# Segment maxima of a graph attention kernel: scanning the scores in PSUM instead of in a copy in SBUF

## The chip, the cores and the metric

One core of one Trainium2 chip. The metric is the device time of one execution in microseconds, taken as the median of several runs. Times of instructions come from one further execution that the hardware profiler recorded.

## What is computed

A layer of graph attention followed by a routed feed-forward layer, over 3125 nodes of 256 features and 50000 edges that are sorted by destination in the inputs and regrouped by source node in the kernel.

```python
qe = q[s] * SCALE + (edge_attr @ Wq_rpe + bq_rpe)      # s: source node, 16 heads of 8
ke = k[t] + (edge_attr @ Wk_rpe + bk_rpe)              # t: other node
compat = einsum('ehd,ehd->eh', qe, ke)
m = segment_max(compat, s); ex = exp(compat - m[s])
attn = ex / (segment_sum(ex, s)[s] + EPS)
out = segment_sum(v[t] * attn[..., None], s)           # then x + out, LayerNorm, routed FFN
```

The change lies in the line with `segment_max` and the exponential behind it.

## The kernel before, in words

Three stages run one after the other: `order_edges` sorts the edges into buckets by source node and writes one record for each edge, `attend` does the attention, `feed_forward` the rest. The change touches `attend` alone.

`attend` goes through the edge slots in 28 chunks (NSC) of 16 tiles of 128 edges. A chunk is done in 4 steps (b = 0 to 3), a batch of 4 tiles in each. Every engine has its own program, written out by hand in the same frame (`all_steps`): a few unrolled steps, a loop whose body holds three chunks (RING = 3 buffers), and unrolled steps at the end. The engines meet only through semaphores, and each does its instructions strictly in the order written. In one step they work on different batches: TensorE prepares the batch after the current one and sums a batch that is seven behind.

GpSimd gathers the key and value rows of each tile (L851, 16 indirect DMAs a chunk, through the indices in the records). SyncE loads the records of a chunk (L827) once an earlier chunk's scores are done, and the queries (L819). TensorE builds keys and queries in PSUM (L1180, L1184, L1198), transposes one-hot matrices into `ps_rows` (L1155) and attribute columns into the same bank (L1172), and sums weighted values into `ps_z` (L1125). ScalarE copies those transposes out (`node_rows` L891, `attr_rows` L909), copies the keys (L914) and makes the one-hot matrices (L898, L917). VectorE multiplies keys by queries (L1073), reduces to scores (L1088), weighs the values (L1058) and adds the sums into `acc` (L1051).

The segment maxima of chunk m are made while the next chunk runs. The 2048 edges of a chunk are 8 parts (PARTS) of W = 256 consecutive edges; with 16 heads that is 128 rows of 256 scores. The scans run as minima of negated scores. All of it uses one PSUM bank, `P_max` (`ps_max` in the profile), of 512 columns:

- step b = 0, TensorE: the scores are transposed into columns 0 to 255 of `P_max` (L1136), and the differences of neighbouring source numbers go into columns 256 to 511 (L1138, L1140). Then come the transposes of L1155, two sums (L1125) and the transposes of L1172, which wait for `node_rows` since they write the bank that ScalarE copies from.
- step b = 0, ScalarE: it waits for L1140, copies the scores to `scores` in SBUF (L876, `score_rows`), writes `changes` as the absolute differences times a huge number (L877), copies a row of a small table (`pen`, L881), and only then `node_rows` (L891) and the distances of the next batch (L898).
- step b = 0, VectorE: forward scan (L988) and backward scan (L992) of each row, `end_values` (L996).
- step b = 1: a matmul gathers the values at the ends of the parts into columns 0 to 15 of `P_max` (L1148); two scans of 8 elements chain them over the parts (L1002, L1003); after a few small operations a matmul spreads the carried values back over the 128 rows, columns 16 to 31 (L1160). With these VectorE makes `carry` (L1012, L1014), repeats the two scans with it (L1016, L1018) and subtracts (L1021); all that stands in its queue ahead of the reduction L1088 and of an addition into `acc` (L1051).
- step b = 1 and 2: exponential on ScalarE (L933), transposes back (L1166), and a matmul (L1144, step 3) for the factor that rescales a node which began in an earlier chunk.

The seam matmuls write over the scores that lie in `P_max`; the copy in SBUF is what L1016 and L1021 still read. In VectorE's step 1 the order is: addition of the first half of a batch (L1051), `carries` (L1002 to L1008), product (L1073), weighing (L1058), `full_maxima` (L1012 to L1023), reduction (L1088), addition of the second half (L1051). TensorE's next sums (L1125, step 2) wait until a `ps_z` bank has been added.

Of the kernel before, what the change touches and what calls it, by code (L numbers as in the profile page):

```python
# [8 lines left out]
ALU = mybir.AluOpType  # L9
ACT = mybir.ActivationFunctionType  # L10
# [6 lines left out]
HEADS, QK = 16, 128  # L17
# [8 lines left out]
BIG = 2.0**100  # L26
# [17 lines left out]
PARTS = 8  # L44
# [598 lines left out]
def attend(nc, c, records, kv_rows):  # L643
# [7 lines left out]
    with ExitStack() as ctx:  # L651
        def sb(name, shape, dt=F32):
            return ctx.enter_context(nc.sbuf_tensor(name, shape, dt))
# [22 lines left out]
        score = sb("score", [128, RING, PT, PARTS, HEADS])  # L676
        src_wide = sb("src_wide", [128, PT, PARTS, HEADS])
        W = PT * 128
        scores = sb("score_rows", [128, W])
        changes = sb("changes", [128, W + 1])  # L680
        run = sb("run", [128, 4, W])
        ends = sb("part_ends", [HEADS, NPART, 2])
# [3 lines left out]
        pen = sb("chain_pen", [HEADS, 3, PARTS])  # L686
        head_of = sb("head_of", [128, HEADS])
# [171 lines left out]
        def _(act):  # L859
# [9 lines left out]
            def step(n, cyc, p, b):  # L869
                m = n - 1  # L870

                if b == 0 and exists(m, NSC):

                    act.wait_ge(rows_transposed, m + 3)
                    act.wait_ge(shifted_ready, m + 1)
                    nc.scalar.activation(scores[:], P_max[:, 0:W], ACT.Copy)  # L876
                    nc.scalar.activation(changes[:, 1:W], P_max[:, W + 1:2 * W], ACT.Abs, scale=BIG).then_inc(rows_ready, 1)  # L877
                    act.wait_ge(table_step, 9)
                    if not isinstance(m, int) or m > 0:
                        act.wait_ge(max_step, m * MAX_STEPS - 6)  # L880
                    nc.scalar.activation(pen[:], table[:, bass.ds(m, 1)].rearrange("h a t k -> h (a t) k"), ACT.Copy).then_inc(pen_ready, 1)  # L881
# [56 lines left out]
        def _(dve):  # L938
# [22 lines left out]
            def counted(ins):  # L961
                ins.then_inc(max_step, 1)
# [22 lines left out]

            def scan_forward(m):
                dve.wait_ge(rows_ready, m + 1)
                counted(nc.vector.tensor_tensor_scan(run[:, 0], changes[:, 0:W], scores[:], BIG, ALU.add, ALU.min))  # L988

            def scan_backward(m):  # L990
                after(m, 1)
# [6 lines left out]
            def carries(m):  # L998
                dve.wait_ge(ends_gathered, m + 1)
                dve.wait_ge(pen_ready, m + 1)  # L1000
                after(m, 3)
                counted(nc.vector.tensor_tensor_scan(chain_f[:, 1:PARTS + 1], pen[:, 0], P_max[0:HEADS, PARTS:2 * PARTS], chain_f[:, 0:1], ALU.add, ALU.min))  # L1002
                counted(nc.vector.tensor_tensor_scan(chain_b[:, ::-1], pen[:, 1, ::-1], P_max[0:HEADS, 0:PARTS][:, ::-1], BIG, ALU.add, ALU.min))  # L1003
                after(m, 5)
                counted(nc.vector.tensor_tensor(carry_heads[:, 0], chain_f[:, 0:PARTS], pen[:, 2], ALU.add))
                counted(nc.vector.tensor_tensor(carry_heads[:, 1, 0:PARTS - 1], chain_b[:, 1:PARTS], pen[:, 2, 1:PARTS], ALU.add))
                after(m, 6)
                counted(nc.vector.tensor_copy(chain_f[:, 0:1], chain_f[:, PARTS:PARTS + 1]))  # L1008

            def full_maxima(m):  # L1010
                dve.wait_ge(carry_spread, m + 1)
                counted(nc.vector.tensor_tensor(carry_parts[:], part_of[:], P_max[:, 2 * PARTS:4 * PARTS].rearrange("p (j k) -> p j k", k=PARTS), ALU.mult))  # L1012
                after(m, 9)
                counted(nc.vector.tensor_reduce(carry[:], carry_parts[:], AX.X, ALU.add))  # L1014
                after(m, 10)
                counted(nc.vector.tensor_tensor_scan(run[:, 2], changes[:, 0:W], scores[:], carry[:, 0:1], ALU.add, ALU.min))  # L1016
                after(m, 11)
                counted(nc.vector.tensor_tensor_scan(run[:, 3, ::-1], changes[:, W:0:-1], run[:, 2, ::-1], carry[:, 1:2], ALU.add, ALU.min))  # L1018
                after(m, 12)
                dve.wait_ge(exp_ready, m + 1)  # L1020
                nc.vector.tensor_tensor(shifted[:, 0:W], scores[:], run[:, 3], ALU.subtract)  # L1021

                nc.vector.tensor_tensor(shifted[0:HEADS, W:W + 1], carry[0:HEADS, 0:1], run[0:HEADS, 3, 0:1], ALU.subtract).then_inc(shifted_ready, 1)  # L1023

# [79 lines left out]
        def _(pe):  # L1104
# [7 lines left out]
            def step(n, cyc, p, b):  # L1112
# [32 lines left out]
                if b == 1 and exists(m, NSC):  # L1145
                    pe.wait_ge(max_step, m * MAX_STEPS + 3)
                    pe.wait_ge(rows_ready, m + 1)
                    nc.tensor.matmul(P_max[0:HEADS, 0:2 * PARTS], head_of[:], end_values[:].rearrange("p j k -> p (j k)"), start=True, stop=True).then_inc(ends_gathered, 1)  # L1148
                B, g, rg, pg, bb = batch(n, cyc, p, b, 1)
                A, ga, ra, pa, ba = batch(n, cyc, p, b, 2)  # L1150
                if exists(B):
# [5 lines left out]
                sums(range(0, 1))  # L1157
                if b == 1 and exists(m, NSC):
                    pe.wait_ge(max_step, m * MAX_STEPS + 7)
                    nc.tensor.matmul(P_max[:, 2 * PARTS:4 * PARTS], heads_wide[:].rearrange("h k g -> h (k g)"), carry_heads[:].rearrange("h j k -> h (j k)"), start=True, stop=True).then_inc(carry_spread, 1)  # L1160
                if b == 2 and exists(m, NSC):
                    pe.wait_ge(exp_ready, m + 2)
                    pe.wait_ge(weighted_ready, m * NBATCH + RING * NBATCH)
# [387 lines left out]
```

## Time and profile before

| what | value |
|---|---|
| median of 3 runs | 1480.19 us (1479.39 to 1480.23) |
| the profiled execution: its own time | 1482.75 us |
| its span in the trace | 1480.7 us |
| mean granted TensorE clock | 0.82 of full |
| busy: TensorE, VectorE, GpSimd, ScalarE | 1219.5, 1054.3, 831.7, 672.6 us |

The span is the time from the first to the last instruction of the trace. PE is TensorE's matmuls, PEld its weight loads, which overlap them; DVE is VectorE, ACT ScalarE, POOL GpSimd, SP SyncE. A busy time counts the engine's own instructions without waits. Ends of matmuls are modelled, so distances between starts of groups are the safer measure. An arrow `<-` between engines names what ended a wait. The attention stage lies between about 611 and 1262 us; the feed-forward stage follows.

### The profile page before, as it was taken

How to read it: one execution, taken by the hardware profiler on the slowest of the kernel's cores; microseconds unless marked ns; L12 is line 12 of the kernel's file. 1: busy time of each engine (PE TensorE's matmuls, PEld its weight loads, DVE VectorE, ACT ScalarE, POOL GpSimd, SP SyncE). 2: the span in 40 equal slices, each digit the busy share in tenths (PEclk: the TensorE clock that was granted, in tenths of full speed). 3: DMA queues.
4: the chain of work that ended last, by engine and by line, in shares of the span. 5: the costliest groups of instructions: out<-in, count | busy, mean ns of one | idle time of the engine just before them, and what ended most of it. 6: DMA issues, size and time to landing. Idle time of an engine off the chain costs nothing. (4 is left out here: it accounts for less than half of the span.)

```text
span 1480.7 us, 30895 instructions
## 1 busy us (share of the span) xinstructions
PE 1219.5 (82%) x8159; PEld 972.1 (66%) x8159; DVE 1054.3 (71%) x2962; ACT 672.6 (45%) x1738; POOL 831.7 (56%) x858
## 2 busy tenths in 40 slices
PE   6277887778778777379999999999999987489997
PEld 5266665666666666157777777777777765367776
DVE  9365665666566656347888888888888867788993
ACT  0032222222222222257777777777777752233332
POOL 0057777777777777576767777677777740000000
PEclk9975555555555565569999999999999999699999
DMA  9301101110111011567767778777777792400002
GB/s 206 98 22 35 34 29 33 35 34 29 33 34 34 29 33 35 146 184 191 210 200 215 206 208 211 197 217 209 211 212 209 178 138 26 151 16 30 0 0 87
DMA packets 150313, 163.05 MB, mean 110 GB/s; under 512 B 77734, under 2 KB 126966, under 8 KB 150022
## 3 DMA queue, kind: packets, MB, share of 16 engines
q0 software_dynamic: 41216, 100.18, 25.9%
q1 hardware_dynamic: 105326, 58.39, 14.5%
q10 hardware_dynamic: 3736, 4.06, 1.1%
q8 instruction: 16, 0.26, 0.1%
q14 instruction: 19, 0.16, 0.0%
HBM read 118.59 MB, written 23.43 MB: 96 GB/s over the span
## 5 line engine op out<-in xcount | busy, mean ns | idle before, releaser
L851 POOL DMA_INDIRECT kv<-kv_rows,rec x448 | 434.2, 969 | 183.3 <-issue 142.5
L432 POOL DMA_INDIRECT edge_records<-record,slot x392 | 394.2, 1006 | 136.3 <-issue 128.3
L1125 PE MATMUL ps_z<-weighted,onehot 128*128 128x272 f32 x896 | 252.9, 407 | 25.2 <-DVE acc L1051 25.1
L1125 PEld LDWEIGHTS ps_z<-weighted,onehot 128*128 128x128 f32 x896 | 163.8, 193 | 55.4 <-DVE acc L1051 25.9
L624 PEld LDWEIGHTS ps_a<-running,low_rows 128*128 128x128 f32 x784 | 148.3, 286 | 33.9 <-issue 33.9
L624 PE MATMUL ps_a<-running,low_rows 128*128 128x25 f32 x784 | 146.1, 345 | 9.7 <-issue 9.6
L898 ACT ACTIVATE distance<-iota_row,rec 128x128 f32<-128x128 f32 x448 | 141.8, 390 | 4.6 <-DMA rec<-edge_records 4.6
L1058 DVE TENSOR_TENSOR weighted<-kv,ps_weights 128x1024 f32<-128x1024 f32 x112 | 135.7, 1212 | 6.9 <-ACT weights L904 6.9
L614 PE MATMUL ps_a<-ident_bf,low_b 128*128 128x128 bf16 x392 | 93.7, 287 | 48.8 <-DVE same_before L537 48.8
L1184 PE MATMUL ps_qk<-kv,ident 128*128 128x256 f32 x448 | 121.5, 395 | 10.6 <-DMA kv<-kv_rows,rec 10.6
L1051 DVE TENSOR_TENSOR acc<-acc,ps_z 128x272 f32 x224 | 96.1, 429 | 36.8 <-PE ps_z L1125 17.8
L1073 DVE TENSOR_TENSOR product<-keys,ps_qk 128x512 f32<-128x512 f32 x112 | 76.8, 686 | 63.4 <-PE ps_qk L1198 47.2
L537 DVE SCALAR_TENSOR_TENSOR same_before<-ps_a,src_f,below 128x128 f32<-128x128 f32 x392 | 113.1, 345 | 0.0
L456 ACT ACTIVATE record<-attr_sb 128x432 bf16 (+1 forms) x49 | 27.6, 562 | 185.2 <-SPq L409 185.2
L1198 PEld LDWEIGHTS ps_qk<-q_pair,node_rows 128*128 128x128 bf16 x1344 | 80.9, 100 | 40.3 <-issue 39.9
L1198 PE MATMUL ps_qk<-q_pair,node_rows 128*128 128x128 bf16 x1344 | 97.3, 224 | 5.4 <-ACT keys L914 5.4
L914 ACT ACTIVATE keys<-ps_qk 128x512 f32<-128x512 f32 x112 | 66.9, 597 | 70.6 <-PE ps_qk L1184 69.8
L1494 PE MATMUL ps_h<-ff_normed_t,w_sb 128*128 (+1 forms) x320 | 92.7, 453 | 4.4 <-DMA b_sb<-in_L_ffn_b_dram 3.7
L601 PE MATMUL ps_a<-ident_bf,low_hot_b 128*128 128x128 bf16 x392 | 47.9, 297 | 57.1 <-DVE high_hot_b L513 57.1
L615 PE MATMUL ps_a<-ident_bf,whole_b 128*128 128x128 bf16 x392 | 93.6, 281 | 0.0
L1184 PEld LDWEIGHTS ps_qk<-kv,ident 128*128 128x128 f32 x448 | 79.0, 197 | 20.8 <-DMA kv<-kv_rows,rec 12.7
L635 PE MATMUL ps_a<-wqkv_sb,normed_t 128*128 128x512 f32 x100 | 80.5, 952 | 11.8 <-ACT normed_t L470 11.8
(221 smaller groups left out, 2265.4 us busy)
## 6 DMA issues: line engine op xcount, KB each, us to landing
q_pair<-q_sb SPq DMA_DIRECT2D x224, 96.0 KB
rec<-edge_records SPq DMA_DIRECT2D x28, 480.0 KB, 5.7
kv<-kv_rows,rec POOLq DMA_INDIRECT x448
edge_records<-record,slot POOLq DMA_INDIRECT x392, 2.2
kv_rows<-kv_out SPq DMA_DIRECT2D x25, 192.0 KB
x_sb<-in_x_dram ACTq DMA_DIRECT2D x1, 3072.0 KB
attr_sb<-in_edge_attr_dram SPq DMA_DIRECT2D x1, 2646.0 KB
x_again<-in_x_dram SPq DMA_DIRECT2D x4, 640.0 KB, 4.5
```

What stands on the lines that cost most here:

```text
L432: nc.gpsimd.indirect_dma_start(out=records, out_offset=bass.IndirectOffsetOnAxis(ap=slot[:, u, k:k + 1], axis=0), in_=record[:, u, k, :], ...
L537: last = nc.vector.scalar_tensor_tensor(same_before[:, k], S0[k // 4][0:EP, (k % 4) * EP:(k % 4 + 1) * EP], src_f[:, bass.ds(n * HALF + k, ...
L614: nc.tensor.matmul(to, low_b[:, bass.ds(n * HALF + k, 1)].broadcast_to([EP, 128]), ident_b[:], start=True, stop=False)
L615: last = nc.tensor.matmul(to, whole_b[:, bass.ds(n * HALF + k, 1)].broadcast_to([EP, 128]), ident_b[:], start=False, stop=True)
L624: last = nc.tensor.matmul(L0[0:EP, k * NB:(k + 1) * NB], low_rows[:, u, k], before, start=True, stop=True)
L851: nc.gpsimd.indirect_dma_start(out=kv[:, u, t, :], out_offset=None, in_=kv_rows, in_offset=bass.IndirectOffsetOnAxis(ap=rec[:, u, t, DST:D ...
L898: last = nc.scalar.activation(distance[:, t], iota[:, 0:BN], ACT.Abs, scale=-1.0, bias=rec[:, pa, ba * BATCH + t, LOW:LOW + 1])
L1051: nc.vector.tensor_tensor(a, a, bank(pz, bz, k), ALU.add).then_inc(added, 2)
L1058: nc.vector.tensor_tensor(weighted[:, bv % 2, :, :, 0:HEAD_V], kv[:, pv, tiles, QK:KV].rearrange("p t (h d) -> p t h d", d=HEAD_V), P_weig ...
L1125: last = nc.tensor.matmul(bank(pz, bz, k), onehot[:, pz, bz * BATCH + 2 * k + t], weighted[:, bz % 2, 2 * k + t].rearrange("p h d -> p (h ...
L1184: last = nc.tensor.matmul(side(1, slice(2 * i, 2 * i + 2)), ident[:], kv[:, pg, bb * BATCH + 2 * i:bb * BATCH + 2 * i + 2, 0:QK], start=Fa ...
L1198: last = nc.tensor.matmul(side(0)[:, k], node_rows[:, bb % 2, k * 128:(k + 1) * 128], q[:, j], start=False, stop=j == 2, skip_group_check= ...
```

## The change

The buffer `scores` and ScalarE's copy into it go. The first scan, the third scan and the subtraction read columns 0 to 255 of `P_max`. The two seam matmuls write columns 256 to 287, where the differences of the source numbers stood, which are in `changes` by then; three VectorE operations read the seam values there. All semaphore waits stay as they are.

```diff
@@ -676,7 +676,6 @@
         score = sb("score", [128, RING, PT, PARTS, HEADS])
         src_wide = sb("src_wide", [128, PT, PARTS, HEADS])
         W = PT * 128
-        scores = sb("score_rows", [128, W])
         changes = sb("changes", [128, W + 1])
         run = sb("run", [128, 4, W])
         ends = sb("part_ends", [HEADS, NPART, 2])
@@ -873,7 +872,6 @@
 
                     act.wait_ge(rows_transposed, m + 3)
                     act.wait_ge(shifted_ready, m + 1)
-                    nc.scalar.activation(scores[:], P_max[:, 0:W], ACT.Copy)
                     nc.scalar.activation(changes[:, 1:W], P_max[:, W + 1:2 * W], ACT.Abs, scale=BIG).then_inc(rows_ready, 1)
                     act.wait_ge(table_step, 9)
                     if not isinstance(m, int) or m > 0:
@@ -985,7 +983,7 @@
 
             def scan_forward(m):
                 dve.wait_ge(rows_ready, m + 1)
-                counted(nc.vector.tensor_tensor_scan(run[:, 0], changes[:, 0:W], scores[:], BIG, ALU.add, ALU.min))
+                counted(nc.vector.tensor_tensor_scan(run[:, 0], changes[:, 0:W], P_max[:, 0:W], BIG, ALU.add, ALU.min))
 
             def scan_backward(m):
                 after(m, 1)
@@ -999,8 +997,8 @@
                 dve.wait_ge(ends_gathered, m + 1)
                 dve.wait_ge(pen_ready, m + 1)
                 after(m, 3)
-                counted(nc.vector.tensor_tensor_scan(chain_f[:, 1:PARTS + 1], pen[:, 0], P_max[0:HEADS, PARTS:2 * PARTS], chain_f[:, 0:1], ALU.add, ALU.min))
-                counted(nc.vector.tensor_tensor_scan(chain_b[:, ::-1], pen[:, 1, ::-1], P_max[0:HEADS, 0:PARTS][:, ::-1], BIG, ALU.add, ALU.min))
+                counted(nc.vector.tensor_tensor_scan(chain_f[:, 1:PARTS + 1], pen[:, 0], P_max[0:HEADS, W + PARTS:W + 2 * PARTS], chain_f[:, 0:1], ALU.add, ALU.min))
+                counted(nc.vector.tensor_tensor_scan(chain_b[:, ::-1], pen[:, 1, ::-1], P_max[0:HEADS, W:W + PARTS][:, ::-1], BIG, ALU.add, ALU.min))
                 after(m, 5)
                 counted(nc.vector.tensor_tensor(carry_heads[:, 0], chain_f[:, 0:PARTS], pen[:, 2], ALU.add))
                 counted(nc.vector.tensor_tensor(carry_heads[:, 1, 0:PARTS - 1], chain_b[:, 1:PARTS], pen[:, 2, 1:PARTS], ALU.add))
@@ -1009,16 +1007,16 @@
 
             def full_maxima(m):
                 dve.wait_ge(carry_spread, m + 1)
-                counted(nc.vector.tensor_tensor(carry_parts[:], part_of[:], P_max[:, 2 * PARTS:4 * PARTS].rearrange("p (j k) -> p j k", k=PARTS), ALU.mult))
+                counted(nc.vector.tensor_tensor(carry_parts[:], part_of[:], P_max[:, W + 2 * PARTS:W + 4 * PARTS].rearrange("p (j k) -> p j k", k=PARTS), ALU.mult))
                 after(m, 9)
                 counted(nc.vector.tensor_reduce(carry[:], carry_parts[:], AX.X, ALU.add))
                 after(m, 10)
-                counted(nc.vector.tensor_tensor_scan(run[:, 2], changes[:, 0:W], scores[:], carry[:, 0:1], ALU.add, ALU.min))
+                counted(nc.vector.tensor_tensor_scan(run[:, 2], changes[:, 0:W], P_max[:, 0:W], carry[:, 0:1], ALU.add, ALU.min))
                 after(m, 11)
                 counted(nc.vector.tensor_tensor_scan(run[:, 3, ::-1], changes[:, W:0:-1], run[:, 2, ::-1], carry[:, 1:2], ALU.add, ALU.min))
                 after(m, 12)
                 dve.wait_ge(exp_ready, m + 1)
-                nc.vector.tensor_tensor(shifted[:, 0:W], scores[:], run[:, 3], ALU.subtract)
+                nc.vector.tensor_tensor(shifted[:, 0:W], P_max[:, 0:W], run[:, 3], ALU.subtract)
 
                 nc.vector.tensor_tensor(shifted[0:HEADS, W:W + 1], carry[0:HEADS, 0:1], run[0:HEADS, 3, 0:1], ALU.subtract).then_inc(shifted_ready, 1)
 
@@ -1145,7 +1143,7 @@
                 if b == 1 and exists(m, NSC):
                     pe.wait_ge(max_step, m * MAX_STEPS + 3)
                     pe.wait_ge(rows_ready, m + 1)
-                    nc.tensor.matmul(P_max[0:HEADS, 0:2 * PARTS], head_of[:], end_values[:].rearrange("p j k -> p (j k)"), start=True, stop=True).then_inc(ends_gathered, 1)
+                    nc.tensor.matmul(P_max[0:HEADS, W:W + 2 * PARTS], head_of[:], end_values[:].rearrange("p j k -> p (j k)"), start=True, stop=True).then_inc(ends_gathered, 1)
                 B, g, rg, pg, bb = batch(n, cyc, p, b, 1)
                 A, ga, ra, pa, ba = batch(n, cyc, p, b, 2)
                 if exists(B):
@@ -1157,7 +1155,7 @@
                 sums(range(0, 1))
                 if b == 1 and exists(m, NSC):
                     pe.wait_ge(max_step, m * MAX_STEPS + 7)
-                    nc.tensor.matmul(P_max[:, 2 * PARTS:4 * PARTS], heads_wide[:].rearrange("h k g -> h (k g)"), carry_heads[:].rearrange("h j k -> h (j k)"), start=True, stop=True).then_inc(carry_spread, 1)
+                    nc.tensor.matmul(P_max[:, W + 2 * PARTS:W + 4 * PARTS], heads_wide[:].rearrange("h k g -> h (k g)"), carry_heads[:].rearrange("h j k -> h (j k)"), start=True, stop=True).then_inc(carry_spread, 1)
                 if b == 2 and exists(m, NSC):
                     pe.wait_ge(exp_ready, m + 2)
                     pe.wait_ge(weighted_ready, m * NBATCH + RING * NBATCH)
```

## Rows read from the trace of the kernel before

**Rows 1.** Busy line: engine, busy us (share of span) xinstructions
```profile
PE 1219.5 (82%) x8159; PEld 972.1 (66%) x8159; DVE 1054.3 (71%) x2962; ACT 672.6 (45%) x1738; POOL 831.7 (56%) x858
```

**Rows 2.** Windows: us, each engine's busy us (instructions), PEclk, DMA share, GB/s
```profile
690.00:1190.00 500.00, 475.68 (x3783) 381.40 (x3781) 414.51 (x872) 383.97 (x1015) 363.64 (x375) 1.00 0.77 206
1190.00:1262.00 72.00, 55.23 (x309) 40.88 (x307) 47.99 (x99) 25.44 (x70) 15.24 (x16) 0.91 0.51 71
```

**Rows 3.** Waits, 690 to 1190: waiter <- releaser: total us, times, longest
```profile
PE ps_z L1125 <- DVE acc L1051: 20.8, 23, 1.0
...
DVE chain_f L1002 <- PE ps_max L1148: 15.0, 23, 0.8
...
PEld ps_rows L1172 <- ACT node_rows L891: 13.1, 23, 0.6
```

**Rows 4.** Timeline of ScalarE, third and twenty-fifth chunk: start us, length us
```profile
696.41 0.38 ACT L876 ACTIVATE score_rows<-ps_max 128x256 f32<-128x256 f32 x1 [1.09 <-PE ps_max L1140]
...
1163.20 0.39 ACT L876 ACTIVATE score_rows<-ps_max 128x256 f32<-128x256 f32 x1 [1.10 <-PE ps_max L1140]
```

**Rows 5.** Timeline, last step of a chunk and first of the next
```profile
903.29 1.14 PE L1125 MATMUL ps_z<-weighted,onehot 128*128 128x272 f32 x4
...
904.30 0.40 PE L1172 MATMUL ps_rows<-ident_b,rec 128*114 128x128 bf16 x4
...
908.12 0.39 PE L1140 MATMUL ps_max<-last_first,src_wide 128*128 128x128 f32 x2
...
908.55 0.39 ACT L876 ACTIVATE score_rows<-ps_max 128x256 f32<-128x256 f32 x1 [1.10 <-PE ps_max L1140]
908.57 1.14 PE L1125 MATMUL ps_z<-weighted,onehot 128*128 128x272 f32 x4
908.83 0.38 ACT L877 ACTIVATE changes<-ps_max 128x255 f32<-128x255 f32 x1
...
909.20 0.57 ACT L891 ACTIVATE node_rows<-ps_rows 128x512 bf16<-128x512 bf16 x1
...
909.82 0.43 PE L1172 MATMUL ps_rows<-ident_b,rec 128*114 128x128 bf16 x4
```

**Rows 6.** Timeline, TensorE: the first chunk, and a loop trip's first
```profile
656.12 0.40 PE L1172 MATMUL ps_rows<-ident_b,rec 128*114 128x128 bf16 x4 [1.10 <-ACT node_rows L891]
...
929.87 1.14 PE L1125 MATMUL ps_z<-weighted,onehot 128*128 128x272 f32 x4
...
931.20 0.43 PE L1172 MATMUL ps_rows<-ident_b,rec 128*114 128x128 bf16 x4 [0.20 <-ACT node_rows L891]
```

**Rows 7.** Timeline, second step of the chunk that starts at 907 us
```profile
913.52 0.22 DVE L1002 TENSOR_TENSOR_SCAN chain_f<-chain_pen,chain_f,ps_max 16x8 f32<-16x8 f32 x1 [0.61 <-PE ps_max L1148]
...
918.94 0.42 DVE L1051 TENSOR_TENSOR acc<-acc,ps_z 128x272 f32 x1
...
919.41 1.19 PE L1125 MATMUL ps_z<-weighted,onehot 128*128 128x272 f32 x4 [0.90 <-DVE acc L1051]
```

**Rows 8.** Line groups, whole span: busy us, mean ns | idle before
```profile
L1051 DVE TENSOR_TENSOR acc<-acc,ps_z 128x272 f32 x224 | 96.1, 429 | 36.8 <-PE ps_z L1125 17.8 <-DVE acc L1051 13.7 <-DVE acc L1037 1.6
...
L1016 DVE TENSOR_TENSOR_SCAN run<-changes,carry,score_rows 128x256 f32<-128x256 f32 x28 | 21.0, 751 | 1.0
...
L992 DVE TENSOR_TENSOR_SCAN run<-changes,run 128x256 f32<-128x256 f32 x28 | 19.1, 681 | 0.0
...
L1021 DVE TENSOR_TENSOR shifted<-score_rows,run 128x256 f32<-128x256 f32 x28 | 11.9, 425 | 1.0
...
L996 DVE TENSOR_TENSOR end_values<-part_of,run 128x16 f32<-128x16 f32 x28 | 4.9, 175 | 1.0
...
L1012 DVE TENSOR_TENSOR carry_parts<-part_of,ps_max 128x16 f32<-128x16 f32 x28 | 4.6, 165 | 0.0
```

**Rows 9.** Line groups, GpSimd's gathers, 690 to 1190 us
```profile
L851 POOL DMA_INDIRECT kv<-kv_rows,rec x375 | 363.7, 970 | 134.6 <-issue 113.2 <-DMA rec<-edge_records 18.7 <-DVE weighted L1058 2.7
```

**Rows 10.** DMA issues, 1180 to 1205: KB each, us to landing
```profile
rec<-edge_records SPq DMA_DIRECT2D x1, 480.0 KB, 18.4
```

## The prediction, made before the changed kernel ran

> **What bounds the kernel now.** I read the page first. Its busy line has TensorE ahead with 82% of the span, VectorE behind it with 71%, ScalarE with 45% [rows 1]. Those are averages over three stages, so the windows come next. The edit lies in the attention stage alone, and there, from 690 to 1190 us, TensorE is busy for 475.7 of 500 us at a granted clock of 1.00, the 2.4 GHz level; VectorE reaches 414.5, ScalarE 384.0, GpSimd 363.6 [rows 2]. So TensorE is the pace of the loop, and the loop can be shortened only where TensorE stands still. From 1190 us the loop runs empty, and TensorE is busy for 55 of 72 us.
>
> The waits of 690 to 1190 us name the places where it stands still [rows 3]. Each occurs once in a chunk, 23 or 24 times. First, TensorE waits 20.8 us in all (0.90 a chunk) for VectorE's addition into `acc` (L1051). Second, its weight loads wait 13.1 us in all (0.57 a chunk) for ScalarE's `node_rows` (L891) ahead of the transposes of L1172. The chunk that this makes is 21.22 us long: ScalarE's copy starts at 696.41 in the third chunk and at 1163.20 in the twenty-fifth, 22 chunks later [rows 4].
>
> The timeline shows the second wait [rows 5]. In a step without it (the last step of a chunk, at 903 us) the transposes of L1172 start 1.01 us after the group of L1125 ahead of them. In the first step of the next chunk it is 1.25 us, from 908.57 to 909.82. What holds TensorE there is a chain on ScalarE that cannot start before the rows stand in PSUM: the last matmul of L1140 ends at 908.51, the copy of the scores (L876) starts at 908.55, the absolute values (L877) 0.28 us later, then a small copy and `node_rows`, which ends at 909.77. So 0.24 us of this chunk is TensorE waiting, and the first link of the chain is the copy that the change removes. In the first step of each trip of the three-chunk loop the distance is 1.33 us, a stall of 0.32 [rows 6].
>
> **The removed copy.** It takes 0.39 us, but ScalarE starts the next instruction 0.28 us after it [rows 5]; that is what `changes`, `pen`, `node_rows` and all behind them come earlier. ScalarE itself has room, so its busy time is worth nothing, only the stall is. A stall of 0.24 goes whole, one of 0.32 loses 0.28. Of the 24 chunks from 675 to 1164 us, 16 have the short form and 8 the long one (the second, fifth and so on): 16 x 0.24 + 8 x 0.28 = 6.1 us. In the first chunk TensorE stands still for 1.10 us at the same place [rows 6], and 0.28 of it goes. Sum 6.4 us. The three chunks of the emptying loop I count at nothing: TensorE waits there for gathered rows and for VectorE.
>
> Does the 0.24 survive to the next chunk? The next thing that TensorE waits for is the addition of L1051 in the second step, and VectorE's work up to it starts with the seam scan of L1002, which itself sits idle for 0.61 us until TensorE's seam matmul L1148 [rows 7] (15.0 us over 23 chunks [rows 3]). TensorE arrives there 0.24 to 0.28 earlier, VectorE still has a third of a microsecond to spare, and everything behind moves with it: the 0.90 stays 0.90 and the chunk gets shorter. What becomes late next at L1172 is nothing: ScalarE and TensorE come out nearly even there.
>
> **The scores read from PSUM.** Three VectorE instructions of each chunk change their source: the first scan (L988), the third (L1016) and the subtraction (L1021). L988 lies ahead of that idle time, so up to 0.3 us more or less costs nothing. L1016 and L1021 lie in the unbroken VectorE stretch from L1002 (913.52) to the addition at 918.94 that TensorE waits for at 919.41 [rows 7]; what they gain or lose goes straight into the chunk. No row of before shows a scan of 256 elements out of PSUM. The nearest rows are pairs of one shape: 128x16 elementwise with both inputs in SBUF takes 175 ns (L996), with one in PSUM 165 (L1012) [rows 8]. For long rows, 256 elements from SBUF take 425 (L1021) and 16 take 175, 1.04 ns an element; 272 from SBUF would be 442, and L1051, with one input in PSUM, takes 429. So a PSUM operand gives back 10 to 13 ns here. From above, the largest difference between two scans of one size in these rows is 70 ns (L992 against L1016, which starts from a value for each partition); I take that as the upper end of the price, and 13 ns gained as the lower. I take a gain of 10 ns, by the pair nearest in form: 2 x 0.010 x 24 = 0.5 us.
>
> The Trainium skill, page "VectorE: DVE Perf Modes", section "The TRN2 errata — SBUF-src ops pay a fixed extra latency per instruction", speaks against the change: its table has a fixed part of 58 cycles for VectorE from SBUF and 120 from PSUM, which I estimate at 65 ns more per instruction at the 0.96 GHz that the page gives. By that the two instructions would cost 3.1 us over 24 chunks and the sum would be 3.3 us faster instead of 6.9. The rows of this case speak the other way for elementwise work, and none speaks for scans.
>
> **The seam values' new place.** L1148 and L1160 write the same shapes into other columns of the same bank, and three VectorE instructions read them there: no cost, nothing moved. Their semaphores stay, and no wait is added on any engine. What overwrites the scores is now the small matmul of L1144 and the next chunk's transposes, both far behind the subtraction. No DMA is added or moved.
>
> **Who could take the pace.** GpSimd needs 363.7 + 113.2 us for 375 gathers, 1.27 each, 20.35 for the 16 of a chunk [rows 9]; the rest of 21.22 it waits, mostly for records. A chunk of 20.95 leaves it 0.6. No wait of TensorE for gathered rows stands among the waits of this stretch.
>
> **The sum.** 6.4 + 0.5 = 6.9 us. The profiled execution has a span of 1480.7 and a time of 1482.75; minus 6.9 that is 1475.9. It lies 2.6 above the median of 1480.19, so for the median I predict 1473.3, 0.47% faster. A change within 0.2%, 3 us, cannot be told from none.
>
> **Rivals.**
> A fixed price for PSUM (0.11): each scan and subtraction becomes longer by up to the 70 ns bound. Two of them in the stretch behind L1002 give 0.14 a chunk back, 3.4 of the 6.4: 1477.2. For it is that no row shows such a scan; against it are L1012 and L1051 [rows 8]. The page named above is this rival's rule, and its own figure would give 1476.9.
>
> The end of the loop swallows it (0.13): the last chunk's record load takes 18.4 us to land [rows 10], and everything behind waits for it. If its landing is set by the transfers queued and not by its issue, the last chunk starts when it does now, and the time is 1480.2. Against it: the gathers that fill the queues are issued by the same loop and come earlier too; for it: the DMA engines are busy for 0.77 of the loop already [rows 2].
>
> Slower (0.05): PSUM delivers scan elements at a lower rate. One more slot of 1.04 ns an element is 0.27 us on each of L1016 and L1021, 0.53 a chunk in the stretch that TensorE waits for, 12.8 us in all: 1480.2 - 6.4 + 12.8 = 1486.6. It decides from 0.27 a chunk, where the copy's gain is used up. Against it: L1051 reads 272 elements from PSUM at the rate of SBUF, and a scan takes its elements at half that rate.
>
> The copy was not what held TensorE (in none of the three, 0.04): `node_rows` would then stay put, and the time with it. The chain on ScalarE is back to back, which speaks against it.
>
> **How the numbers follow.** The forecast has 0.67. Its own spread: if the copy's whole 0.28 counted in every chunk and the PSUM operand gave 13 ns, the gain would be 25 x 0.28 + 2 x 0.013 x 24 = 7.6 us; the three chunks of the emptying loop, which I count at nothing, could add 0.28 each; and the landing of the last record load, 18.4 us that nothing fixes, I let move by one more microsecond. That reaches 1470.5. Upwards the range goes past the PSUM price into the swallowed gain, to 1479.5, so that about 2 in 10 is left outside. Faster by over 0.2%: the forecast and most of the PSUM price, 0.76. Within 0.2%: the swallowed gain, the copy that held nothing, the rest of the price, 0.19. Slower: 0.05.
>
> **What would show it.** In the profile after: no L876; L891 ends some 0.28 us sooner after L1140; L1172 starts 1.0 us behind L1125 in the first step as elsewhere, and its wait for `node_rows` is gone; the chunk is 20.95 us; TensorE's 0.90 for `acc` stays; L1016 takes 740 ns, L1021 415, L988 no longer than now; the last record load lands about 6 us earlier. A chunk of 21.1 with L1016 near 820 would be the PSUM price; a chunk of 20.95 with an unmoved end the DMA rival; L1016 above 1 us the slower one. I am wrong if TensorE's wait moves from L1172 to another line of the first step, or if the 0.90 grows by what L1172 loses.

## The result, and the profile after

The changed kernel takes 1473.48 us (median of 7 runs, 1466.89 to 1476.86), the kernel before 1480.19 us (7 runs, 1479.39 to 1481.11) beside it: a ratio of 0.9951 with a 95% interval of 0.9932 to 0.9971, so 0.5% faster. The profiled execution took 1468.01 us with a span of 1466.1. Its lines are numbered one to two lower: L875 is the absolute values, L889 `node_rows`, L986 and L1014 the scans that read PSUM, L1019 the subtraction, L1049 the addition, L1123 the sums, L1170 the transposes that waited.

The windows over the loop (columns as in [rows 2]) have TensorE at the same clock and busier in the same 500 us:

```profile
690.00:1190.00 500.00, 477.90 (x3803) 385.25 (x3803) 418.90 (x882) 380.68 (x998) 359.04 (x375) 1.00 0.77 209
```

The waits of 690 to 1190 us, of which [rows 3] are the ones before:

```profile
PE ps_z L1123 <- DVE acc L1049: 20.7, 23, 1.0
...
DVE chain_f L1000 <- PE ps_max L1146: 8.7, 23, 0.6
...
PEld ps_rows L1170 <- ACT node_rows L889: 7.1, 23, 0.4
```

TensorE's weight loads wait 7.1 us for `node_rows` where they waited 13.1, 0.31 a chunk for 0.57, so this wait has shrunk and is not gone; the wait for the addition into `acc` is as it was; and the idle time of VectorE ahead of the seam scan has shrunk from 15.0 to 8.7 us, by the 0.27 a chunk that TensorE comes earlier. The chunk, from the start of the absolute values in the third and in the twenty-fifth chunk (ScalarE's timeline, against [rows 4]):

```profile
692.06 0.38 ACT L875 ACTIVATE changes<-ps_max 128x255 f32<-128x255 f32 x1 [1.10 <-PE ps_max L1138]
...
1152.89 0.39 ACT L875 ACTIVATE changes<-ps_max 128x255 f32<-128x255 f32 x1 [1.09 <-PE ps_max L1138]
```

460.83 us over 22 chunks, 20.95 each against 21.22. The place itself, in the timeline of the same chunk as [rows 5] and [rows 7]:

```profile
896.24 1.14 PE L1123 MATMUL ps_z<-weighted,onehot 128*128 128x272 f32 x4
...
897.24 0.40 PE L1170 MATMUL ps_rows<-ident_b,rec 128*114 128x128 bf16 x4
...
901.06 0.39 PE L1138 MATMUL ps_max<-last_first,src_wide 128*128 128x128 f32 x2
...
901.48 0.39 ACT L875 ACTIVATE changes<-ps_max 128x255 f32<-128x255 f32 x1 [1.09 <-PE ps_max L1138]
901.51 1.14 PE L1123 MATMUL ps_z<-weighted,onehot 128*128 128x272 f32 x4
...
901.88 0.57 ACT L889 ACTIVATE node_rows<-ps_rows 128x512 bf16<-128x512 bf16 x1
...
902.50 0.43 PE L1170 MATMUL ps_rows<-ident_b,rec 128*114 128x128 bf16 x4
...
906.20 0.22 DVE L1000 TENSOR_TENSOR_SCAN chain_f<-chain_pen,chain_f,ps_max 16x8 f32<-16x8 f32 x1 [0.36 <-PE ps_max L1146]
...
912.07 1.18 PE L1123 MATMUL ps_z<-weighted,onehot 128*128 128x272 f32 x4 [0.89 <-DVE acc L1049]
```

L1138 ends at 901.45, and the absolute values start at once in the copy's place; `node_rows` ends 1.00 us behind L1138 (901.88 + 0.57), where it was 1.26. L1170 starts 0.99 us behind the sums in the first step, where the last step before it has 1.00. TensorE's 0.89 us for the addition is there as before.

TensorE changes its work 35 times in a chunk. Taking the distance from each such start to the next, as a mean over 23 chunks of the loop, 33 of the 35 agree between the two traces to 2 ns. The sums ahead of the transposes go from 1.281 to 1.019 us, and the stretch with the wait for the addition from 1.292 to 1.287. Nothing else in the chunk moved.

The instructions that changed their source (line groups, as in [rows 8]):

```profile
L1014 DVE TENSOR_TENSOR_SCAN run<-changes,carry,ps_max 128x256 f32<-128x256 f32 x28 | 20.9, 747 | 1.0
...
L986 DVE TENSOR_TENSOR_SCAN run<-changes,ps_max 128x256 f32<-128x256 f32 x28 | 19.0, 680 | 1.4 <-ACT changes L875 1.4
...
L1019 DVE TENSOR_TENSOR shifted<-ps_max,run 128x256 f32<-128x256 f32 x28 | 11.9, 425 | 1.0
...
L1010 DVE TENSOR_TENSOR carry_parts<-part_of,ps_max 128x16 f32<-128x16 f32 x28 | 4.6, 165 | 0.0
```

The third scan takes 747 ns for 751, the subtraction 425 for 425. The first scan takes 680 ns on the mean where it took 690 (medians 679 and 685); its line before was:

```profile
L988 DVE TENSOR_TENSOR_SCAN run<-changes,score_rows 128x256 f32<-128x256 f32 x28 | 19.3, 690 | 1.7 <-ACT changes L877 1.7
```

The elementwise 128x16 from PSUM (L1010) is what it was.

Not all of the profiled execution's 14.6 us is the change. From the start of the transposed scores (L1136 before, L1134 after) in the second chunk to that in the twenty-sixth it is 509.18 us before and 502.66 after, 6.5 us. The rest lies ahead of the second chunk, 4.1 us, and behind the twenty-sixth, 3.9 us, where the experiments had to tell whether the change has a part in it.

### The profile page after: what moved, and what is told of

Same layout as the page of the kernel before. It is cut to its first block and busy times, and to the rows that moved or that the text cites. A ratio compares the mean times of both kernels' runs of the same rounds, so it can differ in the third digit from the quotient of the medians.

```text
span 1466.1 us, 30867 instructions
## 1 busy us (share of the span) xinstructions
PE 1211.5 (83%) x8159; PEld 967.4 (66%) x8159; DVE 1053.4 (72%) x2962; ACT 665.4 (45%) x1710; POOL 828.1 (56%) x858
## 5 line engine op out<-in xcount | busy, mean ns | idle before, releaser
L850 POOL DMA_INDIRECT kv<-kv_rows,rec x448 | 429.7, 959 | 174.8 <-issue 144.4
L1123 PE MATMUL ps_z<-weighted,onehot 128*128 128x272 f32 x896 | 252.0, 406 | 25.0 <-DVE acc L1049 25.0
L1123 PEld LDWEIGHTS ps_z<-weighted,onehot 128*128 128x128 f32 x896 | 163.4, 193 | 54.9 <-DVE acc L1049 25.8
L1049 DVE TENSOR_TENSOR acc<-acc,ps_z 128x272 f32 x224 | 96.1, 429 | 37.2 <-PE ps_z L1123 25.5
L1071 DVE TENSOR_TENSOR product<-keys,ps_qk 128x512 f32<-128x512 f32 x112 | 76.8, 686 | 60.6 <-PE ps_qk L1196 48.8
L635 PE MATMUL ps_a<-wqkv_sb,normed_t 128*128 128x512 f32 x100 | 84.3, 993 | 11.8 <-ACT normed_t L470 11.8
L1182 PEld LDWEIGHTS ps_qk<-kv,ident 128*128 128x128 f32 x448 | 78.6, 196 | 20.9 <-DMA kv<-kv_rows,rec 12.9
```

The source lines that it names most:

```text
L850: nc.gpsimd.indirect_dma_start(out=kv[:, u, t, :], out_offset=None, in_=kv_rows, in_offset=bass.IndirectOffsetOnAxis(ap=rec[:, u, t, DST:D ...
L1049: nc.vector.tensor_tensor(a, a, bank(pz, bz, k), ALU.add).then_inc(added, 2)
L1123: last = nc.tensor.matmul(bank(pz, bz, k), onehot[:, pz, bz * BATCH + 2 * k + t], weighted[:, bz % 2, 2 * k + t].rearrange("p h d -> p (h ...
L1182: last = nc.tensor.matmul(side(1, slice(2 * i, 2 * i + 2)), ident[:], kv[:, pg, bb * BATCH + 2 * i:bb * BATCH + 2 * i + 2, 0:QK], start=Fa ...
```

## The experiments

The measure that tells the experiments apart best is the loop, 24 chunks, worked out from each trace as just said; it agrees between two executions of one kernel to 0.05 us, where whole times of one kernel spread over some 10 us.

| kernel | median us | ratio to before, 95% | 24 chunks | one chunk |
|---|---|---|---|---|
| before, two profiles | 1480.2; again 1479.70 | 0.9998 (0.9982 to 1.0014) | 509.18; 509.13 | 21.22 |
| changed, two profiles | 1473.48; again 1474.88 | 0.9951; 0.9947 (0.9924 to 0.9970) | 502.66; 502.70 | 20.94 |
| changed, copy put back | 1483.66 | 1.0014 (0.9999 to 1.0029) | 508.80 | 21.20 |
| before, copy moved back | 1474.56 | 0.9943 (0.9921 to 0.9964) | 503.02 | 20.96 |
| before, copy twice | 1486.51 | 1.0047 (1.0028 to 1.0066) | 515.63 | 21.48 |
| before, addition first | 1469.70 | 0.9929 (0.9904 to 0.9954) | 498.94 | 20.79 |
| changed, addition first | 1462.69 | 0.9868 (0.9844 to 0.9892) | 492.23 | 20.51 |
| changed, addition earlier | 1459.94 | 0.9863 (0.9834 to 0.9892) | 488.74 | 20.36 |

A ratio is against the kernel before on the same chip: its median was 1480.18 us beside the copy twice, the addition earlier, the addition first in the kernel before and that kernel's second run, and 1482.33 beside the four others (the first run of the changed kernel is the one of the section above).

### The copy alone, without its reader

```diff
 # the changed kernel
+        scores = sb("score_rows", [128, W])
...
                     act.wait_ge(shifted_ready, m + 1)
+                    nc.scalar.activation(scores[:], P_max[:, 0:W], ACT.Copy)
                     nc.scalar.activation(changes[:, 1:W], P_max[:, W + 1:2 * W], ACT.Abs, scale=BIG)...
```

> The changed kernel with ScalarE's copy of the scores put back in its old place; nothing reads it, the scans still read PSUM. Theory (the gain is the copy's 0.28 us in the chain on ScalarE that TensorE waits for, and PSUM is read at no price): the stall ahead of the attribute transposes in the first step is back (1.25 us behind the sums instead of 1.0), the chunk is 21.2 us, between the 2nd and the 26th chunk some 509 us as before the change, and the time is within 1 us of the kernel before. Rival (the gain lies in VectorE's reads from PSUM): the chunk stays at 20.95 and the time near 1473.

The loop is back at 508.80 us, and the time at that of the kernel before within its interval: 1.3 us above it, where within 1 us was expected. The waits of 690 to 1190 us show the wait ahead of the transposes as before the change, 13.2 us, and the line groups show that the scans read PSUM meanwhile:

```profile
PE ps_z L1125 <- DVE acc L1051: 20.4, 23, 0.9
...
PEld ps_rows L1172 <- ACT node_rows L891: 13.2, 23, 0.6
```

```profile
L1016 DVE TENSOR_TENSOR_SCAN run<-changes,carry,ps_max 128x256 f32<-128x256 f32 x28 | 20.9, 747 | 1.0
...
L1021 DVE TENSOR_TENSOR shifted<-ps_max,run 128x256 f32<-128x256 f32 x28 | 11.9, 424 | 1.0
```

This kernel differs from the kernel before in the source of three VectorE instructions (and the seam's place), from the changed one in the copy alone. So the copy is worth 508.80 - 502.66 = 6.1 us, and PSUM as a source is worth 509.18 - 508.80 = 0.4 us, a gain. The second figure rests on one trace of this kernel and is taken up again below.

### The copy kept, but out of the way

```diff
 # the kernel before
-                    nc.scalar.activation(scores[:], P_max[:, 0:W], ACT.Copy)
-                    nc.scalar.activation(changes[:, 1:W], ..., ACT.Abs, scale=BIG).then_inc(rows_ready, 1)
+                    nc.scalar.activation(changes[:, 1:W], ..., ACT.Abs, scale=BIG)
...
                     nc.scalar.activation(node_rows[:, bb % 2], P_nodes[:], ACT.Copy).then_inc(node_rows_ready, 1)
+                if b == 0 and exists(m, NSC):
+                    nc.scalar.activation(scores[:], P_max[:, 0:W], ACT.Copy).then_inc(rows_ready, 1)
```

> The kernel before with the copy kept, but moved behind the one-hot copy node_rows on ScalarE; all scans read SBUF as before. Theory: the stall of TensorE goes although nothing reads PSUM, the first scan waits some 0.3 us longer for the copy, which the 0.6 us of idle time ahead of the seam scan covers; chunk 20.95 to 21.0 us, time 1473 to 1475. Rival (reads from PSUM): no change, 1480. Rival (the first scan's delay is on the path): chunk 21.2 us or more.

The loop takes 503.02 us: nearly the whole gain with no read from PSUM. The timeline of the first step (ScalarE L876, L890, L892, TensorE L1126, L1173, VectorE L989):

```profile
907.58 0.39 ACT L876 ACTIVATE changes<-ps_max 128x255 f32<-128x255 f32 x1 [1.09 <-PE ps_max L1141]
907.60 1.14 PE L1126 MATMUL ps_z<-weighted,onehot 128*128 128x272 f32 x4
...
907.97 0.57 ACT L890 ACTIVATE node_rows<-ps_rows 128x512 bf16<-128x512 bf16 x1
...
908.45 0.36 ACT L892 ACTIVATE score_rows<-ps_max 128x256 f32<-128x256 f32 x1
...
908.60 0.43 PE L1173 MATMUL ps_rows<-ident_b,rec 128*114 128x128 bf16 x4
...
908.84 0.69 DVE L989 TENSOR_TENSOR_SCAN run<-changes,score_rows 128x256 f32<-128x256 f32 x1 [0.25 <-ACT score_rows L892]
```

`node_rows` (L890) now stands second, the transposes start 1.00 us behind the sums, and the copy (L892) holds up the first scan by 0.25 us instead. That delay comes out of VectorE's idle time ahead of the seam scan, which falls to 0.01 us on the mean of 24 chunks (0.64 before, 0.38 in the changed kernel): used up, and hardly exceeded, as the loop lies only 0.3 to 0.4 us above the changed kernel's, the size of the PSUM term just worked out. The gain of the change is a matter of ScalarE's order, and taking the copy away is one way to get it.

### The copy twice

```diff
 # the kernel before
+                    nc.scalar.activation(run[:, 2], P_max[:, 0:W], ACT.Copy)
                     nc.scalar.activation(scores[:], P_max[:, 0:W], ACT.Copy)
```

> The kernel before with a second copy of the scores on ScalarE right ahead of the first, into a buffer that is free then; nothing reads it. Theory (what ScalarE does between the transposed rows and node_rows is on the path, link by link): the stall of the first step grows by 0.28 us, chunk 21.5 us, 24 chunks 6.7 us longer than 509.2, time 1487 to 1489. The first scan waits longer too, but idle time covers it. Rival (the copy is hidden and only its removal lets something else go): no change.

24 chunks take 6.5 us longer, 0.27 each (6.7 were expected), and the time is 0.47% longer, 1486.5 us and just under the 1487 to 1489 that were expected. The timeline of the first step shows the links (L876 and L877 the two copies, L878 the absolute values, L892 `node_rows`):

```profile
911.55 0.38 ACT L876 ACTIVATE run<-ps_max 128x256 f32<-128x256 f32 x1 [1.09 <-PE ps_max L1141]
911.57 1.14 PE L1126 MATMUL ps_z<-weighted,onehot 128*128 128x272 f32 x4
911.83 0.38 ACT L877 ACTIVATE score_rows<-ps_max 128x256 f32<-128x256 f32 x1
...
912.09 0.39 ACT L878 ACTIVATE changes<-ps_max 128x255 f32<-128x255 f32 x1
...
912.47 0.57 ACT L892 ACTIVATE node_rows<-ps_rows 128x512 bf16<-128x512 bf16 x1
...
913.09 0.43 PE L1173 MATMUL ps_rows<-ident_b,rec 128*114 128x128 bf16 x4 [0.38 <-ACT node_rows L892]
```

The second copy and the absolute values each start 0.26 to 0.28 us behind the instruction ahead of them, and the transposes start 1.52 us behind the sums: 0.99 without the copy, 1.25 with one, 1.52 with two.

### Both kernels once more

No edit; a second profile of each.

> The changed kernel once more, for a second profile: in the first one the loop from the 2nd to the 26th chunk accounts for 6.5 of 14.6 us, the rest lies in the first chunk (4 to 5 us) and in the last three (4 us). Theory (those two parts vary from execution to execution and have nothing to do with the change): this profile has the same 502.7 us in the loop, within 0.5, and another length of the first chunk and of the end. Rival (the change shortens them too): both are again 4 us shorter than before the change.

> The kernel before once more, for a second profile. Theory (the first chunk and the end vary from execution to execution whatever the kernel): the loop from the 2nd to the 26th chunk is 509.2 us within 0.5; the first chunk takes some 41 us where TensorE's granted clock stays at 0.50 to 0.63 up to 660 us, and 35 to 37 where it rises earlier; the end from the 26th chunk on, 297.4 us in the first profile, comes out at 292 to 298. Rival (the kernel before has a longer end than the changed one): 297 again.

The loop comes out the same to 0.05 us, 502.70 and 509.13. The rest doesn't. From GpSimd's first gather to the first transposed scores the ten traces of this study have 35.1 to 36.5 us in three (the changed kernel's first profile, the copy put back, the copy moved back) and 40.5 to 41.6 in seven, both profiles of the kernel before and the changed kernel's second one among them. From the twenty-sixth chunk to the last addition they have 72.1 to 78.6 us: 78.60 and 73.14 for the kernel before, 74.61 and 76.10 for the changed one. The first chunk of the kernel before's second profile took 41.1 us with the clock at 0.50 and then 0.58, as its expectation had it; its end, 291.5 us from the twenty-sixth chunk to the last instruction, lies just under the 292 to 298 that were expected, and 6 under its first profile. Beyond the wait in the first chunk that is read further down, a part of the change in either stretch is not to be seen.

### The other stall of the chunk

The changed kernel, with one addition of the second step ahead of the reduction:

```diff
+                if b == 1:
+                    add_sums(1)
                 if exists(B):
                     dve.wait_ge(product_ready, B + 2)
...
-                add_sums(1)
+                if b != 1:
+                    add_sums(1)
```

> The changed kernel with one VectorE operation moved in the second step: the addition of the second half of a batch into acc stands ahead of the reduction to scores instead of behind it. Theory (TensorE's 0.89 us of waiting in the third step ends with that addition): the addition ends some 0.6 us sooner, the wait falls to about 0.3, the chunk from 20.95 to 20.35, and the time by some 14 us to about 1460. Rival (the reduction or the gathers take its place as what comes last; GpSimd needs 20.3 us for a chunk's gathers): a chunk of 20.6 to 20.95 and 1465 to 1473.

TensorE's wait for the addition falls from 20.7 to 6.9 us over 23 chunks, 0.30 each, and the loop by 10.4 us; the time is 1462.69, where about 1460 was expected. The wait fell by the 0.6 us that were expected, the chunk by 0.43 alone, to 20.51 and not to 20.35:

```profile
PE ps_z L1126 <- DVE acc L1049: 6.9, 23, 0.4
```

The distances between TensorE's starts show where 0.17 us of it went: TensorE comes to the next batch's keys (L1181) sooner and starts them 0.390 us behind the transposes of L1173, where the changed kernel has 0.223. In the timeline VectorE's product (L1071) ends at 915.68, just ahead of that start. That TensorE waits for the product here is read from these times and not from a list; the version further down has this wait in its list.

```profile
915.01 0.67 DVE L1071 TENSOR_TENSOR product<-keys,ps_qk 128x512 f32<-128x512 f32 x1
...
915.44 0.39 PE L1173 MATMUL ps_rows<-ident_b,rec 128*114 128x128 bf16 x4
...
915.83 0.60 PE L1181 MATMUL ps_qk<-wstack,attr_rows 114*128 114x256 bf16 x4
```

The same edit to the kernel before:

> The kernel before, copy and scans from SBUF as they were, with the addition of the second half ahead of the reduction as in the version that moved it alone. Theory (the two stalls of a chunk are independent, one behind the other on TensorE): the gain of 10.5 us over 24 chunks is there as well, 498.7 us, time 1470 to 1472; with the copy gone it was 492.2. Rival (one of them absorbs the other): 492 to 495, as without the copy, or 509.

498.94 us, 10.2 less than before; the time of 1469.70 lies just under the 1470 to 1472 that were expected. The waits have the addition down to 7.3 us and `node_rows` at its 13.2:

```profile
PEld ps_rows L1175 <- ACT node_rows L891: 13.2, 23, 0.6
...
PE ps_z L1128 <- DVE acc L1051: 7.3, 23, 0.4
```

So the two stalls stand one behind the other on TensorE, and each edit gives its gain with or without the other: 6.5 and 10.2 alone, 16.95 together.

Then the addition one place further ahead, between the last scan and the subtraction (`full_maxima` calls it there, with `add_sums(1)` in step 1 only where there are no maxima):

```diff
                 counted(nc.vector.tensor_tensor_scan(run[:, 3, ::-1], changes[:, W:0:-1], run[:, 2, ::-1], carry[:, 1:2], ALU.add, ALU.min))
+                between()
                 after(m, 12)
...
-                    full_maxima(m)
+                    full_maxima(m, lambda: add_sums(1))
```

> The changed kernel with the addition of the second half in the second step moved further ahead, between the last scan and the subtraction. Against the version with the addition ahead of the reduction: if VectorE's addition is still what TensorE waits for, its remaining 0.3 us goes and the chunk falls from 20.5 to 20.2; GpSimd needs 20.3 for the gathers, so I expect 20.35 and TensorE's wait for acc to end, with waits for gathered rows in its place now and then; time 1457 to 1461. Rival (the later subtraction delays the exponential, and TensorE waits for that): the same 20.5 or more, with waits for the exponential.

The loop is 488.74 us, 20.36 a chunk, and the time 1459.94, 1.4% under the kernel before: the fastest version of the study, though its interval and that of the changed kernel with the addition first overlap. The windows and waits of 690 to 1160 us, and GpSimd's line:

```profile
690.00:1160.00 470.00, 465.38 (x3693) 370.39 (x3694) 401.96 (x853) 367.01 (x971) 353.67 (x368) 1.00 0.79 216
```

```profile
PE ps_qk L1182 <- DVE product L1072: 4.6, 23, 0.2
POOL kv L850 <- DMA rec<-edge_records: 4.6, 5, 2.1
POOL kv L850 <- DVE weighted L1057: 3.3, 11, 0.3
```

```profile
L850 POOL DMA_INDIRECT kv<-kv_rows,rec x368 | 354.4, 963 | 116.6 <-issue 108.7 <-DMA rec<-edge_records 4.6 <-DVE weighted L1057 3.3
```

No wait of TensorE for the addition is left; TensorE is busy for 465.4 of 470 us, and what remains is 0.2 us a chunk for VectorE's product. GpSimd takes (354.4 + 108.7) / 368 x 16 = 20.13 us for the gathers of a chunk, and waits 7.9 us more in the stretch. I had expected the chunk of 20.35, but with TensorE waiting for gathered rows, and there is no such wait in this stretch: GpSimd does not hold TensorE here. At most 0.2 us a chunk is left to gain here by moving instructions alone, since TensorE's busy time (465.4 of 470 us) makes 20.16 us of the chunk, close to GpSimd's 20.13; no run tried it.

## Why the prediction was right, and where it missed

**The stall.** It named TensorE's wait for `node_rows` and the copy as the first link of the chain behind it. The copy put back, moved and doubled show it from three sides. The distance from the sums to the transposes, 1.281 us before and 1.019 after, makes 6.3 us over 24 chunks; the prediction had 6.1, and the comparison of the copy put back has 6.1. The split was a little off: the 16 short forms go from 1.25 to 0.99 us, the 8 long ones from 1.33 to 1.07, so both lose 0.26, where 0.24 and 0.28 were forecast. One sign missed: the wait for `node_rows` was to be gone, and the weight loads still have 7.1 us of it. It costs TensorE little, as the transposes start 0.99 us behind the sums in 16 of the 24 chunks, like elsewhere; the 0.07 us more in the other 8 are left. The first chunk's 0.28 is there as far as it can be read: TensorE's wait is 0.78 us in the changed kernel's profile (and in its second one), 1.10 in the one before [rows 6], 0.98 in its second and 1.19 with the copy put back:

```profile
650.59 0.40 PE L1170 MATMUL ps_rows<-ident_b,rec 128*114 128x128 bf16 x4 [0.78 <-ACT node_rows L889]
```

**What is late next.** Nothing took the place of the wait, and the 0.90 us for the addition stayed. VectorE's spare time ahead of the seam scan carried it, as foreseen, and the copy moved back shows how far it reaches: some 0.6 us.

**PSUM as a source.** This is the term whose working missed. It took 10 ns off each instruction, from a pair of 16 elements (L996 and L1012) and from L1051, and expected 740 and 415 ns. Measured are 747 and 425: the scan gives back 4 ns, the elementwise subtraction nothing, although it is of the kind from which the 10 ns came. The sum of 0.5 us came out near the 0.4 of the comparison, but the two durations carry only 0.1 of it (4 ns x 24). TensorE's stretch with the wait for the addition is 1.288 to 1.296 us in the four traces with the scans from SBUF and the addition in its old place, and 1.274 to 1.287 in the three from PSUM, some 11 ns less on the mean. The same seven traces show where these lie. VectorE goes from the third scan to the next instruction in 782 ns where it took 788, and from the subtraction to the next in 341 where it took 343. That is 7 ns, 0.2 us over 24 chunks. The rest, about the 5 ns by which the two profiles of the kernel before differ in this stretch, is not pinned to an instruction.

The Trainium skill, page "VectorE: DVE Perf Modes", section "The TRN2 errata — SBUF-src ops pay a fixed extra latency per instruction", has a fixed part of 120 cycles for a source in PSUM against 58 in SBUF, by the prediction's estimate 65 ns more for each instruction. That would have made the third scan 816 ns and the subtraction 490, which is not what these instructions show, each of which has its other input in SBUF. With 747 and 425 ns the first and the third rival, PSUM at a price, are out, and with the copy put back the fourth, a copy that held nothing.

**The end of the loop.** The last chunk's record load was to come earlier with the loop, and did: it was issued at 1170.81 us, where it was 1181.42 before (4.1 us of the difference lie ahead of the second chunk), and GpSimd's gathers wait for it 11.2 us, 12.8 before:

```profile
1188.47 0.94 POOL L850 DMA_INDIRECT kv<-kv_rows,rec  x1 [11.21 <-DMA rec<-edge_records]
```

In all ten traces the first gather behind this load starts 14.2 to 17.5 us after the transposed scores of the 26th chunk, though these start anywhere from 1163.0 to 1189.8 us. So the second rival, a landing that stays where it was, is out as well; how long the end takes varies, with either kernel.

**GpSimd.** It had room, as the prediction worked out: 359.7 + 114.7 us for 375 gathers are 20.24 us a chunk of 20.95, and TensorE's waits for gathered rows in this window come behind the loop's end.

```profile
L850 POOL DMA_INDIRECT kv<-kv_rows,rec x375 | 359.7, 959 | 141.2 <-issue 114.7 <-DMA rec<-edge_records 24.6 <-DVE weighted L1056 1.8
```

**The total.** 6.9 us were predicted, 6.7 measured between the medians, and 6.5 in the loop's 24 chunks, for which the prediction had 6.6. That the median came out 0.2 us from the forecast is luck: single executions of the changed kernel spread over 10 us, its second median is 1474.88, and within the loop a stall term that was up to 0.2 us short met a PSUM term that was 0.1 to 0.3 too large. The low end of the range was added up a little wrong: its terms give 9.5 us and so 1470.7, not 1470.5.

## What to carry to other kernels

A copy on an engine that is not the bottleneck (ScalarE was busy for 45% of the span and 77% of the loop) can still cost nearly its full issue distance, where it stands at the head of a short chain that the pacing engine waits for. The price here, 0.26 to 0.27 us a chunk, lies near that distance (0.28 us) and not near the copy's duration (0.39). Ask first whether the copy may stand later in its queue: here that gave the same 0.5% without touching what reads it. And where one stall of the pacing engine is found, list all that occur once in a chunk: the second one here was worth more, and moving a single instruction by a few places took it.

## What the runs showed that was not expected

Two executions of one kernel differed by 6 us in the first chunk, and the difference goes with TensorE's granted clock. The windows of the changed kernel's two profiles, first the one of 1466.1 us, then the one of 1473.0 (columns as in [rows 2]; the third number from the end is the granted clock):

```profile
632.00:640.00 8.00, 5.67 (x51) 3.92 (x51) 2.93 (x5) 6.84 (x17) 5.87 (x8) 1.00 0.70 194
640.00:647.00 7.00, 4.12 (x32) 2.96 (x30) 3.60 (x10) 3.86 (x11) 5.48 (x6) 0.76 0.69 202
647.00:655.00 8.00, 6.13 (x51) 5.04 (x48) 3.60 (x11) 4.45 (x12) 6.13 (x7) 0.78 0.61 177
```

```profile
632.00:640.00 8.00, 6.16 (x39) 4.89 (x40) 1.37 (x2) 4.20 (x10) 5.91 (x7) 0.50 0.67 192
640.00:647.00 7.00, 6.22 (x29) 3.49 (x27) 1.97 (x3) 3.75 (x9) 5.43 (x6) 0.50 0.67 188
647.00:655.00 8.00, 6.06 (x38) 4.60 (x36) 3.43 (x10) 3.50 (x9) 5.91 (x7) 0.50 0.63 179
```

In the first, the clock is at its upper level (2.4 GHz) in 632 to 640 us; in the two windows behind, it is granted 0.76 and 0.78 on the mean, and TensorE is busy for 4.1 of the 7 us of the first of them. In the second, it stays at the lower level (1.2 GHz) in all three, with TensorE busy for longer in the first two. GpSimd's gathers keep the same pace in both: the 32nd starts 38.8 and 39.0 us after the first. From the first gather to the first transposed scores that makes 35.1 us against 41.3; at the second chunk's scores 4.7 us of the difference are left. The ten traces agree: the mean granted clock of 640 to 660 us is 0.83 to 0.97 in the three that have 35.1 to 36.5 us for this stretch, and 0.54 to 0.65 in the seven that have 40.5 to 41.6. No run changed the clock by itself, so that it is the cause is argued from these traces. A single profile against a single profile would have credited the change with 14.6 us, more than twice its worth.
